# Two output projections between the last scores, and a new order of the feed-forward's first products

**Trace summary.** One profiled execution on the slowest core, in us unless ns is written; L12 is line 12 of the kernel. 1 busy time (PEld: TensorE's weight loads), 2 busy tenths in 40 slices (PEclk: granted clock), 3 DMA queues, 4 the chain that ended last, 5 costly groups with the idle time before them and its releaser, 6 DMA issues.

```text
span 229.4 us, 4949 instructions
## 1 busy us (share of the span) xinstructions
PE 204.0 (89%) x2034; PEld 192.0 (84%) x2034; DVE 161.6 (70%) x268; ACT 94.9 (41%) x173; POOL 75.0 (33%) x78
## 2 busy tenths in 40 slices
PE   0154969999997999999999999999999999999994
PEld 0033849998774789999999899899999999999994
DVE  2698897984967787502537557456998799998872
ACT  3578857799862327662315413406320221000000
POOL 2141698201854342312555826609700000000000
PEclk9999999999999999999999999999999999999999
DMA  6999000000000020033079910401120220000003
GB/s 190 278 311 390 29 0 4 0 3 0 6 3 3 4 91 1 3 102 112 0 227 278 295 71 7 176 3 40 64 83 0 94 91 1 3 0 0 3 0 106
DMA packets 5598, 17.64 MB, mean 77 GB/s; under 512 B 997, under 2 KB 1832, under 8 KB 5320
## 3 DMA queue, kind: packets, MB, share of 16 engines
q1 hardware_dynamic: 5576, 17.32, 23.8%
HBM read 16.66 MB, written 0.67 MB: 75 GB/s over the span
## 4 chain that ended last, share of the span: by engine, by line
PE 74%; DVE 13%; issue 4%; DMA 4%; ACT 3%; POOL 1%; SPq 1%; DVEq 0%
PE ps L256 19%; PE ps L258 18%; PE ps L257 18%; PE ps L1394 4%; DMA tw<-tok_weight 4%; PE ps L1235 3%; PE ps L1442 2%; DVE rden L934 2%; PE ps L1278 2%; DVE stat L811 1%; PE ps L1253 1%; ACT vblk L603 1%; PE ps L1132 1%; PE ps L1265 1%; PE ps L1422 1%
## 5 line engine op out<-in xcount | busy, mean ns | idle before, releaser
L1070 DVE TENSOR_TENSOR gx<-maskb,oT 128x1184 fp32r<-128x1184 uint8 x32 | 45.2, 1441 | 5.2 <-PE ps L258 5.1
L1034 DVE COPY_PREDICATED vT<-maskb,ps 128x592 f32<-128x592 uint8 x28 | 23.3, 832 | 26.1 <-PE ps L258 26.1
L256 PE MATMUL ps<-x2hi,velo 128*128 128x296 f32 x128 | 39.6, 309 | 0.3 <-DVE vT L1034 0.3
L256 PE MATMUL ps<-gx,oelo 128*128 128x296 f32 x128 | 38.5, 300 | 0.0
L258 PE MATMUL ps<-gx,oehi 128*128 128x296 f32 x128 | 38.3, 299 | 0.0
L258 PE MATMUL ps<-x2hi,vehi 128*128 128x296 f32 x128 | 38.2, 298 | 0.0
L257 PE MATMUL ps<-gx,oehi 128*128 128x296 f32 x128 | 38.1, 298 | 0.0
L257 PE MATMUL ps<-x2lo,vehi 128*128 128x296 f32 x128 | 38.0, 297 | 0.0
L256 PEld LDWEIGHTS ps<-x2hi,velo 128*128 128x128 f32 x128 | 24.1, 188 | 0.7 <-DVE vT L1034 0.6
L257 PEld LDWEIGHTS ps<-x2lo,vehi 128*128 128x128 f32 x128 | 24.2, 189 | 0.0
L257 PEld LDWEIGHTS ps<-gx,oehi 128*128 128x128 f32 x128 | 24.1, 189 | 0.0
(11 more groups left out here) (144 smaller groups left out, 460.3 us busy)
## 6 DMA issues: line engine op xcount, KB each, us to landing
veraw<-value_w SPq DMA_DIRECT2D x8, 512.0 KB, 4.4
oeraw<-output_w SPq DMA_DIRECT2D x8, 512.0 KB, 4.7
maskb<-mask_rows SPq DMA_DIRECT2D x8, 296.0 KB, 7.3
xp<-x_rows SPq DMA_DIRECT2D x6, 336.0 KB, 9.2
wqraw<-w_qkv SPq DMA_DIRECT2D x1, 1280.0 KB, 12.6
w2raw<-w_qkgate SPq DMA_DIRECT2D x1, 1088.0 KB, 14.5
tw<-tok_weight SPq DMA_DIRECT2D x1, 768.0 KB, 8.1
out<-yo SPq DMA_DIRECT2D x4, 148.0 KB, 1.9
```

The source lines that it names most:

```text
L256: pe.matmul(o, llo, rhi, start=start, stop=False)
L1034: dve.copy_predicated(by_half(vT[:, c, 0:T]), by_half(maskb[:, c * NE + e]), ps[:, VB[n % 2]:VB[n % 2] + 2, 0:HALF]).then_inc(sm["sel_read ...
L1070: dve.tensor_tensor(gx[:, k % NGR].rearrange("p a b t -> p a (b t)"), bcast(maskb[:, k], 1, 2), oT[:, c].bitcast(F32), ALU.mult).then_inc( ...
```

**Old kernel.**

| what | value |
|---|---|
| time, median of 3 runs | 230.74 us (230.67 to 230.85) |
| profiled execution | 231.26 us, span 229.4 us |
| TensorE busy | 204.0 us, 89% of the span |
| VectorE, ScalarE, GpSimd busy | 161.6, 94.9, 75.0 us |
| granted TensorE clock | 1.0 of full speed in all slices |
| TensorE's idle time for a releaser, 53 to 101 us | 1.9 us for yT (2 waits, longest 1.6), 0.7 us for others |
| start of the fourth scores, of the value products | 66.21 us, 100.42 us |
| one q/k product (six matmuls), start to start | 0.83 us (93.27 to 94.10) |

**Reference program.**

```
h = embed(x)                                    # 16 x 37 x 256
h = h + attention(layernorm(h)) @ Wout + bout   # num = exp(q_rot k_rot), den = sum(exp(q k)): two sets of scores
x2 = layernorm(h)                               # the second layer norm
q, k = x2 @ w_q, x2 @ w_k
gates = sigmoid(x2 @ w_gate)                    # best of 8 experts for each head and token
values, attention, output of the chosen experts
h = h + sum over heads
```

**Modification.** Output projections 0 and 1 wait for two blocks of yT in place of three, and stand between the two sets of scores of the fourth block; `denominators` of the third block stand inside the first set. Projections 2 and 3 and the fourth denominators follow the second set. The banks of the projections are new, and so are the waits that guard them: the fourth `attend` waits for residuals 0 and 1, q/k product 0 for residuals 0 to 3, q/k product 1 for three blocks of yT. `turn_x2(0)` leaves the middle of the fourth `attend` and stands in `D_ORDER`, which has a new order. On VectorE residual 3 comes ahead of the fourth reciprocal and `x2_lo(3)` ahead of residual 5. Of six unread products three are left.

```diff
@@ -290,12 +290,13 @@
 
 
         NOP = (NB - 1) * BI * S // R
-        OPB = [(4 + g // 2, g % 2 * D) if g < NOP else (1, (g - NOP) * D) for g in range(G)]
-
-
-        D_ORDER = [("turn", 0), ("turn", 1), ("turn", 2), ("gate", 0), ("gate", 1), ("gate", 2), ("qk", 0), ("out", 4),
-                   ("out", 5), ("qk", 1), ("turn", 3), ("qk", 2), ("qk", 3), ("turn", 4), ("qk", 4), ("turn", 5),
-                   ("qk", 5), ("gate", 3), ("qk", 6), ("gate", 4), ("gate", 5)]
+        NAHEAD = (NB - 2) * BI * S // R
+        OPB = [((6, 4, 1)[g // 2], g % 2 * D) for g in range(G)]
+
+
+        D_ORDER = [("turn", 0), ("turn", 1), ("gate", 0), ("turn", 2), ("gate", 1), ("gate", 2), ("qk", 0),
+                   ("out", 4), ("out", 5), ("turn", 3), ("qk", 1), ("qk", 2), ("turn", 4), ("qk", 3), ("turn", 5),
+                   ("gate", 3), ("qk", 4), ("gate", 4), ("qk", 5), ("gate", 5), ("qk", 6)]
         D_ORDER += [("qk", n) for n in range(7, 12)] + [("mask", 0)] + [("qk", n) for n in range(12, 4 * C2)]
 
 
@@ -970,15 +971,15 @@
             x2_lo(0)
             ln_apply(1, 2)
             x2_lo(1)
+            residual(3)
             x2_lo(2)
             denominators(NB - 1)
             normalise(NB - 1)
-            residual(3)
             ln_apply(1, 3)
             residual(4)
+            x2_lo(3)
             residual(5)
             ln_apply(1, 4)
-            x2_lo(3)
             ln_apply(1, 5)
             x2_lo(4)
             x2_lo(5)
@@ -1212,7 +1213,7 @@
                 for _ in range(n):
                     pe.matmul(ps[:, bank, :], w2hi[:, 0, 0:P], w2hi[:, 0, 0:512], start=True, stop=True)
 
-            def scores(b, kind):
+            def scores(b, kind, between=None):
 
                 late = b * BI * 2 // B + 1
                 pe.wait_ge(sm["rope_t"], 2 * QSTEPS * KC * late)
@@ -1234,6 +1235,8 @@
                                 qry = (qun if kind else qrot)[rows, c, i].rearrange("p a b -> p (a b)")
                                 ins = pe.matmul(ps[0:2 * S, 2 * t + r, o:o + JS * S], key, qry, start=True, stop=True)
                     ins.then_inc(sm["s_ps"], 1)
+                    if t == 0 and between is not None:
+                        between()
 
             def attend(b):
                 if b < 2:
@@ -1241,11 +1244,11 @@
                     pe.wait_ge(sm["rope_t"], rope_reads(NPJ - 1 if b else PJ.index(("qk", 1, 1, 1))))
                 if b >= 2:
                     pe.wait_ge(sm["yT_ready"], b - 1)
+                if b == NB - 1:
+                    pe.wait_ge(sm["h1_ready"], NAHEAD)
                 for ii in range(BI):
                     if ii % 2 == 0:
                         pe.wait_ge(sm["en_late_ready" if ii else "en_ready"], b + 1)
-                    if b == NB - 1 and ii == 2:
-                        turn_x2(0)
                     for c in range(KC):
                         u = c * BI + ii
                         for j in range(JP):
@@ -1269,7 +1272,7 @@
             def out_proj(g):
                 if g < NOP:
                     pe.wait_ge(wout_in, 16)
-                    pe.wait_ge(sm["yT_ready"], NB - 1)
+                    pe.wait_ge(sm["yT_ready"], NB - 2 if g < NAHEAD else NB - 1)
                 else:
                     pe.wait_ge(sm["yT_pad"], 1)
                     pe.wait_ge(sm["yT_ready"], NB)
@@ -1293,17 +1296,21 @@
                 ins.then_inc(sm["x2T_ps"], 1)
 
             for b in range(NB):
-                scores(b, 0)
-                if b:
-                    denominators(b - 1)
-                scores(b, 1)
-                if b == NB - 1:
-                    out_proj(0)
-                    out_proj(1)
+                if b < NB - 1:
+                    scores(b, 0)
+                    if b:
+                        denominators(b - 1)
+                    scores(b, 1)
+                    attend(b)
+                else:
+                    scores(b, 0, lambda: denominators(NB - 2))
+                    for g in range(NAHEAD):
+                        out_proj(g)
+                    scores(b, 1)
+                    for g in range(NAHEAD, NOP):
+                        out_proj(g)
                     denominators(b)
-                    for g in range(2, NOP):
-                        out_proj(g)
-                attend(b)
+                    attend(b)
 
             NQ = NH2 * DH2
 
@@ -1320,9 +1327,9 @@
             def qk2_job(n):
                 hf, c, kind = QK2[n]
                 if n == 0:
-                    pe.wait_ge(sm["h1_ready"], 2)
+                    pe.wait_ge(sm["h1_ready"], NOP)
                 elif n == 1:
-                    pe.wait_ge(sm["h1_ready"], NOP)
+                    pe.wait_ge(sm["yT_ready"], NB - 1)
                 elif n < 4:
                     pe.wait_ge(sm["yT_ready"], NB)
                 else:
@@ -1348,17 +1355,14 @@
             keep_clock(2, 0)
             for kind, n in D_ORDER:
                 if kind == "turn":
-                    if n:
-                        turn_x2(n)
-                        if n < GI:
-                            keep_clock(1, 0)
+                    turn_x2(n)
+                    if n == 1:
+                        keep_clock(1, 0)
                 elif kind == "gate":
                     gate_job(n)
                 elif kind == "mask":
                     turn_onehot()
                 elif kind == "out":
-                    if n == NOP:
-                        keep_clock(2, 1)
                     out_proj(n)
                 else:
                     qk2_job(n)
```

**After the run.** New time over old: 1.0063, so slower.

The changed kernel took 232.91 us (median of 7 runs, 231.61 to 233.35) against 230.74 us before (7 runs, 230.43 to 231.70). The ratio is 1.0063, with a 95% interval from 1.0035 to 1.0092: slower. The forecast had the direction, but 232.91 us lies outside its range of 230.3 to 231.9.

What follows compares the result with a forecast made beforehand. The prediction took TensorE to bound the kernel. One q/k product of 0.83 us left after turn 4, less a gain of 0.38, made it about 0.4 us slower: 231.1 us, range 230.3 to 231.9.

Steps and rivals of the forecast that it cites:

- The wait of 1.57 us is filled and the lead doesn't reach the end.: Ahead of the first output projection: fourth attention ends near 74.6 us instead of 76.8, output 4 moves only from 82.40 to 81.65.
- Turn 4 waits for VectorE with only two q/k products ahead of it, and one is left to do after it.: At turn 4, near 86.95 us: TensorE idles about 1.4 us before it, and one product of 0.83 us remains afterwards.
- The order costs 0.4 us.: Sum over the stage up to the value products: 0.83 - 0.38, so about 0.4 us slower.
- The new waits are priced as idle time alone.: Ahead of gates 0 and 2, output 4 and turn 4: later waits counted as idle time, about 1.4 us before turn 4.
- Losing three of six unread products matters little.: Filler products on TensorE, about 0.25 us each: three of six go, mattering little, as they mostly stood in waits.

**Why the prediction was right in direction and wrong in size.**

The main cause of the measured slowdown: TensorE's granted clock falls from 1.00 (2.4 GHz) to 0.50 (1.2 GHz) in the wait ahead of output projection 4, so that projections 4 and 5 run at half speed, 3.50 us in place of 1.95. The short waits of the new order bring this on: they leave TensorE busy for 4.57 of the 6.20 us ahead of the fall, and with unread products put into them (busy for 6.17 of 6.20) the clock stayed at 1.00 in the trace. From the start of projection 4 to the start of turn 3 the changed kernel needs 3.33 us (81.58 to 84.91); with unread products in the waits and the order as changed it needs 1.79 (80.81 to 82.60). Everything from turn 3 to the value products takes 17.65 us in both. So the fall costs 1.54 us in the traced execution, and the time with the waits filled was 231.51 us in place of 232.91.

Step by step:

- *The wait of 1.57 us is filled and the lead doesn't reach the end.* Right. From the fourth scores to projection 4 it took 15.38 us in place of 16.19: a gain of 0.81, forecast as 0.75. The fourth attention ended at 74.6 us in place of 76.8; at turn 0, which now stands behind it, 0.76 us of this lead was left (75.09 in place of 75.85), and 0.82 at the reciprocal (78.93 in place of 79.75), which VectorE's order keeps behind `x2_lo(2)`.
- *Turn 4 waits for VectorE with only two q/k products ahead of it, and one is left to do after it.* Right. With the clock held, moving turn 4 behind the third product (with three unread products ahead of it in place of seven) cut the stretch from turn 4 to the value products from 13.91 to 13.16 us, 0.75 us for a forecast of 0.83, and the time from 231.51 to 230.49 us.
- *The order costs 0.4 us.* Somewhat low. With the clock held the stretch from the fourth scores to the value products is 34.82 us against 34.21 before, 0.61 us more, and the time of 231.51 us lies inside the forecast range of 230.3 to 231.9. Projection 4 to turn 4 took 5.53 us, where the forecast had 5.3 (81.65 to 86.95): VectorE stood 0.30 us between the statistics of group 5 and the norm of group 4, for which the trace names no releaser.
- *The new waits are priced as idle time alone.* This is the step that failed. The forecast took projections 4 and 5 at the durations of before; it named the later waits (the gates, projection 4, turn 4) but carried no term for the clock, which had held through a single wait of 1.57 us in the trace of before. They took 3.50 us in place of 1.95. The stretch from the fourth scores to the value products grew by 36.36 - 34.21 = 2.15 us in the traces, of which 1.54 is the fall and 0.61 the order; the medians lie 2.17 us apart, of which filling the waits took away 1.40.
- *Losing three of six unread products matters little.* In the new order this held: with the three put back, two of them just ahead of projection 4, the kernel took 233.0 us and the mean clock was below 0.995 in all four executions; in the traced one it fell at 79.9 us, before those two had started. In the old order it isn't settled: the kernel before without the same three took 232.23 us, ratio 1.0046 (1.0020 to 1.0073), but its traced fall came ahead of every place from which a product was taken. What held the clock was more products, in all of the waits: with three ahead of gate 0, three ahead of gate 2, four ahead of projection 4 and seven ahead of turn 4, the mean clock was at least 0.998 in 8 of 10 executions. Whether their number or their place decided is not shown.

The Trainium skill, "TensorE: Matmul & The Clock Gate", section "What's actually happening", says that a monitor in the hardware gates the clock by how busy TensorE has been of late. Two traces agree, with 0.50 after a stretch of 6.20 us that was busy for 4.57 (the changed kernel) and 1.00 after one that was busy for 6.17 (the same with its waits filled). Two others show that this share by itself doesn't tell: in the kernel before the clock stayed at 1.00 after 4.61 of 6.20 us ahead of projection 0, and with three products put back it fell after 5.36 of 6.20 us.

What stays open: why the clock seldom falls in the kernel before (a mean below 0.995 in 8 of 44 executions), which has one stretch as thin, and why this mean was below 0.995 in every execution of the changed kernel (7 of 7). In the kernel before the falls don't go away when its 1.57 us wait is filled (3 of 10 were still below 0.995). Where the clock fell in the six untraced executions of the changed kernel, and what it cost there, no trace shows: two of them took 231.61 and 232.02 us at a mean clock of 0.990, the traced one 233.35 us at 0.993. With the order of turn 4 mended and the waits filled the time is 230.49 us, ratio 0.9990 (0.9971 to 1.0010): no gain over the kernel before is shown. A mended order without fillers was not tried.

**What to carry to other kernels.**

When a change turns one wait of TensorE into several shorter ones, give the clock a term of its own, beside the idle time: here none of the waits ahead of the fall was as long as the one of 1.57 us that was removed, and yet the clock fell in the third of them, and the fall cost more (1.54 us) than the order (0.61). To tell the two apart, fill the waits with unread products and compare: in all of the waits they brought 1.40 us back here, while three products, two of them at the end of the thin stretch, brought nothing (233.0 us against 232.91). Before moving work forward, follow the lead to the next engine in order: here 0.81 us of a lead of 2.2 reached projection 4, and the place of turn 4 gave back as much.

**What the runs showed of the hardware.**

- The granted clock was 1.00 (2.4 GHz) or 0.50 (1.2 GHz; windows in between mix the two), and a fall cost 1.54 us here, from 3.33 to 1.79 us for the same stretch.
- In the changed kernel the fall came in a wait of 0.83 us, behind waits of 0.49 and 0.59 us with matmuls between them, and none came in the 1.55 us wait ahead of turn 4 (1.00 throughout 87 to 89 us) nor in the 1.57 us wait of the kernel before in its traced execution. With three unread products fewer in the kernel before, one came right behind that same wait. A single wait's length didn't tell, and neither did the busy share of the 6.2 us ahead: the clock held after 4.61 us in the one execution and fell after 4.61 us in the other.
- The moment of the fall moves between kernels with the same order but for three unread products: 81.3 us in the changed one, 79.9 with the three put back, in stretches that began within 0.2 us of each other.
